# Gates from Exp and Sigmoid instead of Tanh, and another order in the drain of the linear attention

## What was changed

In both feed-forwards the two gates come from the ratio exp(gap): 1/(1 + ratio) and ratio/(1 + ratio), with an addition, a reciprocal and a product on VectorE, in place of two affine steps on tanh(gap/2). In the linear attention beta is taken with Sigmoid instead of Tanh, so the affine steps that turned a tanh into a sigmoid change their constants or become a copy. In the drain, the split of the last gated unit's low part goes from VectorE to GpSimd; TensorE turns the last queries back before the state read of LAST-1, and its unread matmuls change place, number and bank; ScalarE takes the last keys' affine step before the high part of LAST-2; VectorE's layer-norm tiles go behind the last carry.

```diff
--- before.py
+++ after.py
@@ -929,7 +929,8 @@
         first = sb("first", [P, 2, NT])
         chosen = sb("chosen", [P, 2, NT, NE])
         gap = sb("gap", [P, NT])
-        half_tanh = sb("half_tanh", [P, NT])
+        ratio = sb("ratio", [P, NT])
+        total = sb("total", [P, NT])
         weight = sb("weight", [P, 2, NT])
         gates = sb("gates", [P, 2, NT, NE])
         summed = sb("summed", [P, D])
@@ -946,10 +947,10 @@
         begin = max(2, done + 1)
 
         names = ("rank_set", "router_done", "router_read", "logits_done", "route",
-                 "gap_ready", "tanh_ready", "gates_ready", "up_done", "up_read", "mid_done", "mid_read", "acc_done",
+                 "gap_ready", "ratio_ready", "gates_ready", "up_done", "up_read", "mid_done", "mid_read", "acc_done",
                  "summed_ready", "tail_done", "tail_read", "rows_done", "rows_added", "stored", "slots_set", "fold_ready")
         (rank_set, router_done, router_read, logits_done, route,
-         gap_ready, tanh_ready, gates_ready, up_done, up_read, mid_done, mid_read, acc_done,
+         gap_ready, ratio_ready, gates_ready, up_done, up_read, mid_done, mid_read, acc_done,
          summed_ready, tail_done, tail_read, rows_done, rows_added, stored, slots_set, fold_ready) = (sem(n) for n in names)
         beta_hi_done, beta_lo_done = sem("beta_hi_done"), sem("beta_lo_done")
         block = ctx.enter_context(nc.Block())
@@ -1095,7 +1096,7 @@
                         if n == NT // 2 - 2:
 
                             act.wait_ge(gap_ready, 1)
-                            act.activation(half_tanh[:], gap[:], ACT.Tanh, scale=0.5).then_inc(tanh_ready, 1)
+                            act.activation(ratio[:], gap[:], ACT.Exp).then_inc(ratio_ready, 1)
                         act.wait_ge(mid_done, n + 1)
                         act.activation(hidden[:, 2 * n:2 * n + 2, :], mid[n % 2][:], ACT.Silu).then_inc(mid_read, 1)
 
@@ -1146,14 +1147,17 @@
 
             dve.wait_ge(route, step)
             dve.tensor_tensor(gap[:], top[:, 1, :], top[:, 0, :], ALU.subtract).then_inc(gap_ready, 1)
-            dve.wait_ge(tanh_ready, 1)
-            dve.tensor_scalar(weight[:, 0, :], half_tanh[:], -0.5, 0.5, ALU.mult, ALU.add)
-            dve.tensor_scalar(weight[:, 1, :], half_tanh[:], 0.5, 0.5, ALU.mult, ALU.add).then_inc(route, 1)
+            dve.wait_ge(ratio_ready, 1)
+            dve.tensor_scalar(total[:], ratio[:], 1.0, None, ALU.add).then_inc(route, 1)
             dve.wait_ge(route, step + 1)
+            dve.reciprocal(weight[:, 0, :], total[:]).then_inc(route, 1)
+            dve.wait_ge(route, step + 2)
+            dve.tensor_tensor(weight[:, 1, :], ratio[:], weight[:, 0, :], ALU.mult).then_inc(route, 1)
+            dve.wait_ge(route, step + 3)
             for pick in range(2):
                 dve.tensor_tensor(gates[:, pick, :, :], chosen[:, pick, :, :],
                                   weight[:, pick, :].unsqueeze(2).to_broadcast(wide), ALU.mult).then_inc(route, 1)
-            dve.wait_ge(route, step + 3)
+            dve.wait_ge(route, step + 5)
             dve.wait_ge(slots_set, 1)
             dve.tensor_tensor(slots[:, :, 0:NE], gates[:, 0, :, :], gates[:, 1, :, :], ALU.add).then_inc(gates_ready, 1)
             if carried:
@@ -1240,7 +1244,6 @@
         state = sb("state", [P, 2, LATER, DK])
         minus_half = sb("minus_half", [P, 2 * TPB])
         quarter = sb("quarter", [P, 2 * TPB])
-        half_bias = sb("half_bias", [LH, 1])
         keep = sb("keep", [P, 2, KEEP])
         conv = norm_tiles[-1][:].rearrange("p a t d -> p (a t d)").rearrange("p (a b s) -> p a b s", a=2, b=2)
         stats = sb("stats", [P, 2, 2 * TPB, 6])
@@ -1281,8 +1284,8 @@
             "beta_z", "beta_done", "kept_first", "kept_done", "written", "beta_turned", "beta_copied"))
         turn = (turn_q, turn_k)
 
-        w_loaded, consts_set, half_bias_set, w_hi_done, w_ready = (sem(n) for n in (
-            "w_loaded", "consts_set", "half_bias_set", "w_hi_done", "w_ready"))
+        w_loaded, consts_set, w_hi_done, w_ready = (sem(n) for n in (
+            "w_loaded", "consts_set", "w_hi_done", "w_ready"))
         keep_loaded = [sem(f"keep_loaded{i}") for i in range(2)]
 
         q_proj, k_proj, g_proj, v_proj = (sem(n) for n in ("q_proj", "k_proj", "g_proj", "v_proj"))
@@ -1373,7 +1376,6 @@
 
         @block.gpsimd
         def _(pool):
-            pool.tensor_scalar(half_bias[:], beta_bias[:], 0.5, None, ALU.mult).then_inc(half_bias_set, 1)
             pool.memset(minus_half[:], -0.5).then_inc(consts_set, 1)
             pool.memset(quarter[:], 0.25).then_inc(consts_set, 1)
             ln.constants(pool)
@@ -1472,6 +1474,7 @@
                 ln_d.deviations(pool, 0)
                 gated_low(LAST - 2, BODY - 3)
                 gated_low(LAST - 1, BODY - 2)
+                gated_low(LAST, BODY - 1)
                 ln_d.deviations(pool, 1)
 
             steps(step)
@@ -1674,13 +1677,12 @@
                 score_unit(LAST - 1, BODY - 2)
                 sum_chunks(LAST - 1, BODY - 2)
                 read_state(LAST - 2, BODY - 3, LAST - 4, 0)
-                wait(pe, state_done, LAST)
-                unread(chunks, 4)
+                turn_back(LAST, 0)
+                unread(proj_q, 4)
                 read_state(LAST - 1, BODY - 2, 0, LAST - 1)
-                turn_back(LAST, 0)
                 turn_back(LAST, 1)
-                unread(chunks, 3)
                 score_unit(LAST, BODY - 1)
+                unread(proj_q, 2)
                 sum_chunks(LAST, BODY - 1)
                 wait(pe, added, LAST - 3)
                 project_out(LAST - 3, BODY - 4, head)
@@ -1744,11 +1746,9 @@
                 wait(act, out_done, v - 2 - k % 2)
                 act.activation(gated_hi[:, k % 4, :], gated[:], ACT.Copy).then_inc(gated_hi_done, 1)
 
-            def half_tanh(b):
+            def sigmoid(b):
                 wait(act, beta_z, beta_order.index(b) + 1)
-                wait(act, half_bias_set, 1)
-                act.activation(beta_rows[b], beta_bank[b][0:LH, :], ACT.Tanh, bias=half_bias[:],
-                               scale=0.5).then_inc(beta_done, 1)
+                act.activation(beta_rows[b], beta_bank[b][0:LH, :], ACT.Sigmoid, bias=beta_bias[:]).then_inc(beta_done, 1)
 
             def copy_state(v, k):
                 wait(act, chunks_done, v + 1)
@@ -1758,7 +1758,7 @@
             def step(pair, k, u, of):
                 before = (u - 1, (k - 1) % BODY)
                 if u == 0:
-                    half_tanh(1)
+                    sigmoid(1)
                 if has(u, 2):
                     norm_affine(u - 2, (k - 2) % BODY, 0)
                 if u == 6:
@@ -1791,7 +1791,7 @@
                     normalise(*before, 1)
                 if u == 1:
                     for b in beta_order[1:]:
-                        half_tanh(b)
+                        sigmoid(b)
 
             def drain():
                 norm_affine(LAST - 1, BODY - 2, 0)
@@ -1800,8 +1800,8 @@
                 normalise(LAST, BODY - 1, 0)
                 normalise(LAST, BODY - 1, 1)
                 norm_affine(LAST, BODY - 1, 0)
+                norm_affine(LAST, BODY - 1, 1)
                 gated_high(LAST - 2, BODY - 3)
-                norm_affine(LAST, BODY - 1, 1)
                 copy_state(LAST, BODY - 1)
                 gated_high(LAST - 1, BODY - 2)
                 gated_high(LAST, BODY - 1)
@@ -1846,7 +1846,7 @@
                 i = beta_order.index(b)
                 wait(dve, beta_done, i + 1)
                 wait(dve, written, 16 * i)
-                dve.tensor_scalar(kept[b][:, 0:SEQ], beta_rows[b], -0.5, 0.5, ALU.mult, ALU.add).then_inc(kept_first, 1)
+                dve.tensor_scalar(kept[b][:, 0:SEQ], beta_rows[b], -1.0, 1.0, ALU.mult, ALU.add).then_inc(kept_first, 1)
                 wait(dve, kept_first, i + 1)
                 for t in range(1, TPB):
                     last = dve.tensor_tensor_scan(kept[b][:, SEQ + (t - 1) * P:SEQ + t * P], kept[b][:, t * P:(t + 1) * P],
@@ -1855,8 +1855,8 @@
 
             def copy_beta(bank, first, count):
                 cols = slice(first * LH, (first + count) * LH)
-                dve.tensor_scalar(beta_tok[:, first:first + count, :].rearrange("p t h -> p (t h)"),
-                                  bank[:, cols], 0.5, 0.5, ALU.mult, ALU.add).then_inc(beta_copied, 1)
+                dve.tensor_copy(beta_tok[:, first:first + count, :].rearrange("p t h -> p (t h)"),
+                                bank[:, cols]).then_inc(beta_copied, 1)
 
             def add_out(v, k):
                 n = batch_of(v) * TPB + 2 * (k % 2)
@@ -1975,11 +1975,6 @@
                 dve.tensor_tensor(q_late[:, m, :], qk[:, 0, m, P:], keep[:, m, SEQ:],
                                   ALU.mult).then_inc(q_decayed, 1)
 
-            def gated_low(v, k):
-                wait(dve, gated_hi_done, v + 1)
```

(6 more changed lines are left out.)

## The program it belongs to

```python
def ffn(x, w1, w3, w2, wr):
    probs = softmax(x @ wr.T)                      # 8 experts
    routes_k, indices_k = top_k(probs, 2)
    gates = routes_k / sum(routes_k)
    h = silu(silu(x @ w1.T) @ w3.T) @ w2.T
    for k in range(2):
        out = out.at[indices_k[:, k]].add(gates[:, k:k + 1] * h)

def linear_attention(x):                           # 16 heads, width 128
    q, k, v = x @ Wq, x @ Wk, x @ Wv
    beta, gate = sigmoid(x @ Wb + bb), silu(x @ Wg)
    q, k = (layernorm(silu(causal_conv(t))) for t in (q, k))
    # over the sequence axis of the batch-first input
    S = (1 - b) * S + b * (v k^T);  o = S q
    return (o * gate) @ Wo
```

## The kernel as it stood

| what | value |
|---|---|
| median of 3 runs (range) | 1159.8 us (1159.7 to 1161.72) |
| profiled execution, its time and its span | 1159.7 us, 1157.9 us |
| busy, share of the span | TensorE 97%, VectorE 81%, ScalarE 66%, GpSimd 54% |
| mean granted clock of TensorE | 0.999 |
| VectorE busy in 364 to 388 us | 23.68 of 24.00 us |
| table loads on ScalarE | 2, of 1283 ns each |
| first feed-forward ends, linear attention begins on TensorE | 324.87 us |
| last feed-forward begins on TensorE | 1114.36 us |

### One profiled run, no edit

One profiled execution on the slowest core, in us unless ns is written; L12 is line 12 of the kernel. 1 busy time (PEld: TensorE's weight loads), 2 busy tenths in 40 slices (PEclk: granted clock), 3 DMA queues, 4 the chain that ended last, 5 costly groups with the idle time before them and its releaser, 6 DMA issues. The chain is left out here.

```text
span 1157.9 us, 22545 instructions
## 1 busy us (share of the span) xinstructions
PE 1122.9 (97%) x7600; PEld 904.8 (78%) x7600; DVE 939.1 (81%) x2140; ACT 764.0 (66%) x1527; POOL 628.0 (54%) x1070
## 2 busy tenths in 40 slices
PE   8999999998998999999999999999999999999988
PEld 7443444346767899999999999999999999999866
DVE  6988887867569888888888888888888888888972
ACT  3477676773437767776777777677777767676633
POOL 4020500001715876877786786777687677767620
PEclk9999999999999999999999999999999999999999
DMA  6333333300221112112111211210210211111020
GB/s 187 56 56 57 56 56 57 56 2 35 84 70 37 36 33 85 33 49 70 48 33 36 82 33 49 70 48 33 79 39 33 84 35 49 34 48 33 33 73 1
DMA packets 23450, 60.51 MB, mean 52 GB/s; under 512 B 3367, under 2 KB 8359, under 8 KB 22183
## 3 DMA queue, kind: packets, MB, share of 16 engines
q1 hardware_dynamic: 23335, 59.07, 19.2%
HBM read 44.67 MB, written 2.33 MB: 41 GB/s over the span
## 5 line engine op out<-in xcount | busy, mean ns | idle before, releaser
L1823 DVE SCALAR_TENSOR_TENSOR ln_xn<-l_proj_q,par,ln_xn 128x511 f32<-128x511 f32 (+2 forms) x192 | 142.4, 741 | 97.2 <-ACT ln_xn L1705 94.9
L778 DVE TENSOR_REDUCE a_neg_max<-a_scores 128x1 f32<-128x512 f32 x244 | 154.8, 682 | 30.7 <-PE a_scores L433 28.9
L678 ACT ACTIVATE a_probs<-a_scores_t 128x512 f32<-128x512 f32 x256 | 138.5, 599 | 58.3 <-PE a_scores_t L455 57.2
L96 POOL TENSOR_SCALAR ln_var_eps<-ln_mean_var 128x4 f32<-128x4 f32 (+1 forms) x13 | 3.0, 231 | 284.4 <-DVE ln_mean_var L86 194.5
L1711 ACT ACTIVATE ln_xn<-ln_xn,par 128x512 f32<-128x512 f32 x128 | 92.6, 724 | 93.1 <-DVE ln_xn L1823 93.1
L1410 POOL TENSOR_TENSOR l_k_tok<-l_normed,k_norm 128x384 f32<-128x384 f32 x63 | 64.0, 1016 | 153.9 <-ACT l_normed L1722 153.9
L1823 DVE SCALAR_TENSOR_TENSOR ln_xn<-l_proj_k,par,ln_xn 128x511 f32<-128x511 f32 (+2 forms) x192 | 142.8, 744 | 4.5
L1722 ACT ACTIVATE l_normed<-l_turn_q,l_shift,l_scale 128x128 f32<-128x128 f32 x252 | 95.0, 457 | 20.6 <-POOL l_shift L1403 20.4
L1401 POOL TENSOR_TENSOR l_scale<-l_small,l_minus_half 128x8 f32<-128x8 f32 x64 | 105.1, 1642 | 5.0
L1722 ACT ACTIVATE l_normed<-l_turn_k,l_shift,l_scale 128x128 f32<-128x128 f32 x252 | 95.8, 482 | 0.0
L1781 ACT ACTIVATE l_gate<-l_proj_gv 128x512 f32<-128x512 f32 x64 | 38.3, 598 | 81.6 <-PE l_proj_gv L1488 81.6
(11 more groups left out here) (395 smaller groups left out, 3522.8 us busy)
## 6 DMA issues: line engine op xcount, KB each, us to landing
l_keep<-keep_rows SPq DMA_DIRECT2D x64, 448.0 KB, 3.6
a_stack<-a_dense SPq DMA_DIRECT2D x90, 128.0 KB, 4.3
head_raw<-w_heads SPq DMA_DIRECT2D x8, 1024.0 KB, 6.7
x_tok<-x SPq DMA_DIRECT2D x4, 512.0 KB, 8.1
wo_raw<-w_o SPq DMA_DIRECT2D x1, 2048.0 KB, 11.6
out<-x_tok SPq DMA_DIRECT2D x1, 1920.0 KB
a_stack<-a_max_rows_t SPq DMA_DIRECT2D x64, 4.0 KB
ctx_tok<-w_qkv SPq DMA_DIRECT2D x1, 768.0 KB, 6.6
```

Source lines behind the costliest of these rows:

```text
L678: act.activation(probs[:, n % 2, h, :], scores_t[(4 * n + h) % TURNS][:], ACT.Exp, scale=SOFT_SCALE).then_inc(probs_done, 1)
L778: dve.tensor_reduce(neg_max[:, g % 2, at:at + 1], max_bank(g, j), AX.X, ALU.max, negate=True).then_inc(max_done, 1)
L1823: ins = dve.scalar_tensor_tensor(conv[:, w, m, s:], proj[w][:, 0:SEQ - s], par[:, h, tap:tap + 1], conv[:, w, m, s:], ALU.mult, ALU.add)
```

## Measured

Slower: a run takes 0.68% more time than it did.

The changed kernel took 1168.14 us (median of 4 runs, 1164.84 to 1169.17), the kernel before 1159.87 us beside it (1159.7 to 1161.72). The ratio is 1.0068 with a 95% interval of 1.0055 to 1.0081: slower by about 7.9 us, where 2.65 us were forecast. The four executions had different mean granted clocks of TensorE: 1164.84 us at 0.999, 1167.54 us at 0.997, 1168.75 and 1169.17 us at 0.994. The profiled execution took 1167.14 us, with a span of 1165.3 us and a mean granted clock of 0.997.

The account below looks back on a forecast made before the run. TensorE, 97% busy, was taken to set the pace, so only delays reaching it or a stage boundary count. Terms 0.7 + 1.3 + 0.4 + 0.25 = 2.65 us took 1159.8 to 1162.4 us; likely range 1160.2 to 1164.2.

Parts of the forecast that it names:

- The Exp loads: Feed-forwards: Exp's load hides in the first, the load back to Silu costs 0.7 us; two loads cost the last 0.25 us.
- The Sigmoid term: Linear attention, start: first Sigmoid's load hides; the load for the other three delays VectorE, already waiting and full behind, +1.3 us.
- The drain term: Linear attention, drain: later last keys, mostly regained at the state read, about +0.3; GpSimd's low part +0.6, half absorbed; together +0.4 us.

Follow-up runs that it names:

- the last two experiments: On the kernel before: new drain with eight more unread matmuls, 1160.24 us; Sigmoid alone with an unused tile, 1162.93 us; each beside 1159.67 us.

## Afterwards

### Why the prediction was too low

**The main cause.** The kernel is slower because ScalarE has to load another table for the three later Sigmoids at the start of the linear attention, and because the new drain leaves TensorE idle for 2.54 us; each wait costs its delay, and in many executions TensorE's granted clock falls behind it from 1.00 to 0.50 (from 2.4 to 1.2 GHz), so that useful matmuls run at half speed. Of a ratio of 1.0068 (1.0055 to 1.0081) for the whole change, Sigmoid alone gave 1.0042 (1.0025 to 1.0059), the new drain alone 1.0023 (1.0013 to 1.0033), Exp alone 1.0007 (0.9997 to 1.0016). Filling the new waits with matmuls whose results nobody reads showed the clock's part: the new drain alone went from 1.0023 to 1.0002 (0.9993 to 1.0012), Sigmoid alone from 1.0042 to 1.0024 (1.0014 to 1.0033). By these differences the clock is some 4 of the 7.9 us, an estimate; the rest is the delay of the loads and of the new orders and a slightly slower run of the units in between. The step that failed is the same in both terms: the forecast counted when each result comes and put the clock at nothing.

**The Exp loads were right.** The forecast said that the load for Exp hides in the first feed-forward, that the one back to Silu holds up the stage end by 0.7 us, and that the last feed-forward loses 0.25 us. With Exp alone the two stages grew by 0.75 and 0.36 us in the trace and the median of the kernel by 1.2 us; the interval of the ratio just includes no change. That Exp and Sigmoid lie outside Silu's table was right as well: eight new loads of 1283 ns stand in the trace. The Trainium skill, page "ScalarE: Activation LUTs", section "Table sets: the hidden batching unit", says to batch activations by the set that holds them, not by function; the trace agrees, since Tanh stood among the Silus without a load and Exp and Sigmoid took one on the way in and one on the way back.

**The Sigmoid term was mis-sized: 1.3 us forecast, 4.9 measured (0.42% of 1160.65 us).** The forecast was that the load ahead of the three later Sigmoids holds up VectorE and costs its own length. That delay was right: the load at 352.83 us holds up VectorE and TensorE, and the changed kernel's profile has 1.6 us more between the start of the linear attention and its unit 7. What was left out is what a wait of TensorE does to the matmuls behind it. TensorE waits 1.4 us more at 355 us, beside the 0.6 us and the three waits of 5.4 us in all that the kernel before has up to 400 us. The clock does not fall there in every execution. In a trace of the changed kernel with only the drain's wait filled, TensorE was busy 2.59 of 4.60 us there and then ran at a granted clock of 0.50 for 6.7 us; in one with Sigmoid alone and an unused tile put back it ran at 0.50 from 355.6 to 358.8 us. With Sigmoid alone three of four executions had a mean clock of 0.996 or 0.994 and took 1.8 to 3.6 us more than the one at 0.999. With Sigmoid alone and six unread matmuls in the new wait the kernel took 1163.95 instead of 1165.90 us, and all ten executions stood at 0.998 or 0.999. About 2 us of the term are the clock and 1.5 us the load's delay, an estimate from these differences.

**Another microsecond has a likely but not a settled cause.** In the experiments the untouched units of the linear attention were 0.015 to 0.020 us longer each in the kernels with Sigmoid (11.905 to 11.910 us against 11.889 to 11.890 us), which makes 0.9 to 1.2 us over 61 units; between the profiles of the kernel before and the changed kernel it is 0.77 us over 56 units. The change drops a tile of four bytes per partition, so that later tiles move. With an unused tile in its place the units took 11.867 us, as long as in a kernel with Tanh on the same chip, and the median of GpSimd's subtraction was 1280 ns, as in all five traces with Tanh there (1277 to 1282 ns), and not 1300 to 1304 ns as in the five with Sigmoid and without the tile. The forecast took those units as unchanged. That the slower subtraction makes the units longer isn't shown, nor whether the whole kernel gets back that microsecond; the kernel with the tile ran on another chip than the one without.

**The drain term was mis-sized: 0.4 us forecast, 2.7 measured (0.23% of 1160.48 us).** The forecast let the last keys turn 1.3 us later, gave most of that back at the read of the last state, and added half of what the slower low part on GpSimd costs. It named neither the turn of the last queries, which now stands ahead of the state read and waits for ScalarE, nor what had stood in that gap. For the delays alone it was nearer: in an execution at full clock the drain was 0.80 us longer, 0.38 us by TensorE's order and 0.42 us by the other engines' orders and the low part on GpSimd (1.28 us against 0.69). The gap is what it missed. Before, four unread matmuls of 1.17 us filled it and left 0.59 us idle; now they come behind the turn, and 2.54 us are empty. The changed kernel's profile has the price in three stretches: clock 1.00 with TensorE busy 1.46 of 4 us, then 0.50 for 3.2 us, then 1.00 again. Its drain is 2.44 us longer than before, 1.64 us more than in the execution at full clock. TensorE's order alone cost 0.21%, most of the term. With eight unread matmuls in the wait and the new orders kept, the ratio went from 1.0023 to 1.0002, though the drain stayed 0.78 us longer in the trace.

**Filling one wait was not enough.** In the changed kernel itself the eight matmuls in the drain gave no gain that shows (1169.56 us, a ratio of 1.0073 against 1.0068, four executions each and not in the same job): the drain got 1.47 us shorter, but in the profiled execution the clock fell at the start of the linear attention, where nothing was filled. No kernel with both waits filled was run.

**The 1.5 us in the softmax attention are no cost of the change.** The stage is not touched. TensorE runs its first transposes at a lower pace and then at a higher one, and when the pace rises differs from one execution to the next: between 5 and 7 us it had 20 of them at work in the kernel before and 11 in the changed one. The granted clock reads 1.00 in both stretches, so the column does not show a lower clock there; that the slower pace is the clock is a reading of the pace. The rows show how many TensorE had begun within 9 us, before and after:

```profile
1.52 7.66 PE L593 MATMUL a_ctx_acc<-ident 128*128 128x128 f32 x53 [1.52 <-POOL ident L348]
```

```profile
1.52 7.66 PE L593 MATMUL a_ctx_acc<-ident 128*128 128x128 f32 x41 [1.52 <-POOL ident L348]
```

A kernel with Tanh everywhere and only the drain changed had 47 in its profile, and began its first feed-forward 0.93 us later than the kernel before (286.57 us). The Trainium skill, page "TensorE: Matmul & The Clock Gate", section "What's actually happening", says that the throttled state is the default, that activity releases it, and that the count of slow matmuls at the start varies between runs of one kernel; the eleven traces agree, with 41 to 54 transposes in the same 9 us. So a single profile can carry up to 1.5 us that no edit made, and the parts are judged by medians of whole executions.

### What to carry to other kernels

Where matmuls that nobody reads stand in a gap of TensorE, ask of every reordering whether the gap keeps its filling: price not only when the next result comes, but what the matmuls behind a newly empty stretch cost at half clock (here 1.64 us of a drain of 34.92). A change of activation function can be a change of table (here Exp and Sigmoid took loads behind Silu, Tanh none), and a load of 1.28 us in front of an engine that others wait for costs its delay and, where TensorE waits at the end of the chain, the clock as well. To tell the two apart, fill the wait with unread matmuls and leave all else: what comes back is the clock. Then look in the trace for falls elsewhere, since filling one wait leaves the others.

### What the runs showed of the hardware

A single wait of 2.54 us was followed by a lower clock in the profiled execution (0.50 for 3.2 us behind it), while another execution with the same wait (the new drain alone, a wait of 2.55 us) kept 1.00. TensorE's timeline of that one, where four unread matmuls take 1.17 us instead of 1.71:

```profile
1098.65 0.66 PE L1524 MATMUL l_turn_q<-ident,l_normed 128*128 128x128 f32 x4 [2.55 <-ACT l_normed L1722]
1099.07 1.17 PE L1665 MATMUL l_proj_q<-wo_hi 128*128 128x512 f32 x4
```

So the same instructions can take different times, and the ten executions of the new drain alone lie between 1161.56 and 1165.42 us. Even the kernel before differs: of the 19 executions beside the last two experiments nine took 1161.06 to 1161.60 us at a mean clock of 0.997, and ten took 1158.80 to 1159.67 us at 0.999 or 1.000.

Falls of the clock come in the kernel before as well. Its own profile has one at the start of the linear attention, and the profile of the new drain with its wait filled (1162.63 us) has another near 389 us, in work that is the same in both kernels (the third number from the right is the granted clock):

```profile
325.60:328.80 3.20, 3.20 (x9) 2.16 (x8) 0.86 (x3) 0.68 (x1) 0.00 (x0) 0.50 0.00 0
```

```profile
388.60:391.80 3.20, 3.20 (x11) 2.51 (x11) 0.37 (x2) 2.47 (x5) 2.47 (x3) 0.50 0.40 129
```

That the second one makes the slower nine executions of the kernel before is likely but not shown: the profile of the kernel before is one of the quicker kind.
